# A graph attention layer on one core: only the flat branch weighed, the bias filled in by DMA, two more split groups per chunk

## The edit

Both branches of a target's sums were multiplied by their factors `ab` (two per target and head); now the steep one is left as it is and the flat one is multiplied by `flat_w`. The bias was added to `x` by VectorE; now the bias is loaded by DMA into the place of `x`, and GpSimd's queue issues a DMA that adds `x` onto it. Three finishing steps move forward by two groups. In each of the chunks 1 to 9, groups 14 and 20 are split too: 18 of 32 in place of 16.

```diff
     def split(c, g):
-        return 0 < c < LAST and g % 2 == 1
+        return 0 < c < LAST and (g % 2 == 1 or g in (14, 20))
...
-            sp.dma_start(bias_b[:], bias.rearrange("(a f) -> a f", a=1).to_broadcast([P, F])).then_inc(
-                bias_loaded, 16)
...
-            def load_x(c):
-                sp.dma_start(x_res[:, c % 2, 0:BLOCKS[c]], x_b[:, target_blocks(c)]).then_inc(
-                    xres_loaded[c % 2], 16)
+            def load_bias(c):
+                sp.dma_start(x_res[:, c % 2, 0:BLOCKS[c]],
+                             bias.rearrange("(a b f) -> a b f", a=1, b=1).to_broadcast([P, BLOCKS[c], F])).then_inc(
+                                 bias_loaded[c % 2], 16)
...
+            def add_x(c):
+                pool.wait_ge(bias_loaded[c % 2], 16 * (c // 2 + 1))
+                pool.dma_start(x_res[:, c % 2, 0:BLOCKS[c]], x_b[:, target_blocks(c)],
+                               accum_op=ALU.add).then_inc(xres_loaded[c % 2], 16)
...
             for u in range(NCH * UPC):
                 load_adj(u)
+                if u >= UPC and u % UPC == 2:
+                    add_x(u // UPC - 1)
...
+            add_x(LAST)
...
-            nc.scalar.activation(ab[:], ab_arg, ACT.Exp).then_inc(ab_ready, 1)
+            nc.scalar.activation(flat_w[:], flat_arg, ACT.Exp).then_inc(flat_w_ready, 1)
...
-            nc.vector.tensor_scalar(ab_arg[:, :, :, 0], d_th, 1.0 - SLOPE, 0.0, ALU.mult, ALU.min)
-            nc.vector.tensor_scalar(ab_arg[:, :, :, 1], d_th, SLOPE - 1.0, 0.0, ALU.mult, ALU.min).then_inc(
-                ab_args_ready, 1)
+            nc.vector.tensor_scalar(flat_arg, d_shift.rearrange("p h t -> p t h"), SLOPE - 1.0, 0.0, ALU.mult,
+                                    ALU.min).then_inc(flat_args_ready, 1)
...
             def weigh(c, js):
-                u = stage_raw[:, js.start * H * VA:js.stop * H * VA].rearrange("p (u k w) -> p u k w", k=2, w=W)
-                f = ab[:, MB * c + js.start:MB * c + js.stop].rearrange("p j h s -> p (j h s)").unsqueeze(2)
-                n = (js.stop - js.start) * H * 2
-                return nc.vector.tensor_tensor(u[:, :, 0], u[:, :, 0], f.to_broadcast([P, n, W]), ALU.mult)
+                f = flat_w[:, MB * c + js.start:MB * c + js.stop].unsqueeze(3)
+                return nc.vector.tensor_tensor(branch(js, 1), branch(js, 1),
+                                               f.to_broadcast([P, js.stop - js.start, H, W]), ALU.mult)
...
                 if g == 14:
+                    dve.wait_ge(divided, c + 1)
                     dve.wait_ge(xres_loaded[k], 16 * (c // 2 + 1))
-                    dve.wait_ge(bias_loaded, 16)
-                    add_bias(k, js).then_inc(x_biased, 1)
+                    add_residual(k, js).then_inc(y_ready, 1)
                 if g == 16:
-                    dve.wait_ge(divided, c + 1)
-                    dve.wait_ge(x_biased, c + 1)
-                    add_residual(k, js).then_inc(y_ready, 1)
-                if g == 18:
                     dve.wait_ge(y_ready, c + 1)
                     block_stats(k, js).then_inc(bn_done, 1)
-                if g == 20:
+                if g == 18:
                     dve.wait_ge(bn_done, c + 1)
                     block_means(js).then_inc(mv_ready, 1)
...
             dve.wait_ge(xres_loaded[k], 16 * (LAST // 2 + 1))
-            link(add_bias(k, slice(0, BLOCKS[LAST])))
```

More of the change, by code:

```diff
@@ L126, in gat_kernel @@
         s_steep = sb("s_steep", [P, NT, H], F32)
-        ab = sb("ab", [P, NT, H, 2], F32)
-        bias_b = sb("bias_b", [P, F], F32)
+        flat_w = sb("flat_w", [P, NT, H], F32)
         den_inv = sb("den_inv", [P, MB, H, 1], F32)
@@ L161, in gat_kernel @@
         d_shift = piece(NT * H).rearrange("p (h t) -> p h t", h=H)
-        ab_arg = piece(NT * H * 2).rearrange("p (t h s) -> p t h s", h=H, s=2)
+        flat_arg = piece(NT * H).rearrange("p (t h) -> p t h", h=H)
         p_exp = piece(NT * H).rearrange("p (t h) -> p t h", h=H)
@@ L173, in gat_kernel @@
         ones_set = sem("ones_set")
-        bias_loaded = sem("bias_loaded")
+        bias_loaded = [sem(f"bias_loaded{i}") for i in range(2)]
         att_proj = sem("att_proj")
@@ L194, in gat_kernel @@
         s_shifted = sem("s_shifted")
-        ab_args_ready = sem("ab_args_ready")
+        flat_args_ready = sem("flat_args_ready")
         exps_ready = sem("exps_ready")
-        ab_ready = sem("ab_ready")
+        flat_w_ready = sem("flat_w_ready")
         products_ready = sem("products_ready")
@@ L215, in gat_kernel @@
         den_inverted = sem("den_inverted")
-        x_biased = sem("x_biased")
         divided = sem("divided")
@@ L277, in load_scores @@
                     drow_loaded[c % 2], 16)
-            def load_x(c):
-                sp.dma_start(x_res[:, c % 2, 0:BLOCKS[c]], x_b[:, target_blocks(c)]).then_inc(
-                    xres_loaded[c % 2], 16)
+            def load_bias(c):
+                sp.dma_start(x_res[:, c % 2, 0:BLOCKS[c]],
+                             bias.rearrange("(a b f) -> a b f", a=1, b=1).to_broadcast([P, BLOCKS[c], F])).then_inc(
+                                 bias_loaded[c % 2], 16)
             sp.wait_ge(vals_ready, NP)
-            sp.wait_ge(ab_ready, 1)
+            sp.wait_ge(flat_w_ready, 1)
             load_scores(1)
-            load_x(0)
-            load_x(1)
+            load_bias(0)
+            load_bias(1)
             for c in range(NCH):
@@ L298, in _ @@
                         sp.wait_ge(out_stored, 16 * (c + 1))
-                        load_x(c + 2)
+                        load_bias(c + 2)
             for s, js in enumerate(sides(LAST)):
@@ L400, in _ @@
             nc.scalar.activation(q_exp, s_shift, ACT.Exp, scale=SLOPE).then_inc(exps_ready, 1)
-            act.wait_ge(ab_args_ready, 1)
-            nc.scalar.activation(ab[:], ab_arg, ACT.Exp).then_inc(ab_ready, 1)
+            act.wait_ge(flat_args_ready, 1)
+            nc.scalar.activation(flat_w[:], flat_arg, ACT.Exp).then_inc(flat_w_ready, 1)
             high_parts(0)
@@ L504, in _ @@
             link(nc.vector.tensor_tensor(d_shift, d_col, s_max[:].unsqueeze(2).to_broadcast([P, H, NT]), ALU.add))
-            d_th = d_shift.rearrange("p h t -> p t h")
-            nc.vector.tensor_scalar(ab_arg[:, :, :, 0], d_th, 1.0 - SLOPE, 0.0, ALU.mult, ALU.min)
-            nc.vector.tensor_scalar(ab_arg[:, :, :, 1], d_th, SLOPE - 1.0, 0.0, ALU.mult, ALU.min).then_inc(
-                ab_args_ready, 1)
+            nc.vector.tensor_scalar(flat_arg, d_shift.rearrange("p h t -> p t h"), SLOPE - 1.0, 0.0, ALU.mult,
+                                    ALU.min).then_inc(flat_args_ready, 1)
             def products(q):
@@ L603, in divide @@
                     z, z, den_inv[:, js].to_broadcast([P, js.stop - js.start, H, FO]), ALU.mult)
[L605 to L608, removed]
             def add_residual(k, js):
```

## The program it belongs to

```python
h_prime = (x @ weight.T).reshape(n, heads, f_out)
alpha_src = jnp.sum(h_prime * att_src, axis=-1)
alpha_dst = jnp.sum(h_prime * att_dst, axis=-1)
C = alpha_src[None, :, :] + alpha_dst[:, None, :]
adj_t = adj_matrix.T[..., None]
tau = adj_t * jnp.exp(jnp.maximum(0.2 * C, C))
att_weights = tau / jnp.sum(tau, axis=1, keepdims=True)
z = jnp.einsum('mnh,nhf->mhf', adj_t * att_weights, h_prime)
x = _layernorm(x + z.reshape(n, heads * f_out) + bias, axis=-1)
```

## Where the time went without the edit

| | |
|---|---|
| median of three runs | 1480.08 us (1479.43 to 1481.9) |
| the profiled execution, its time | 1476.78 us |
| its span in the profile | 1474.9 us |
| TensorE (PE) busy | 1419.1 us, 96% |
| VectorE (DVE) busy | 1418.8 us, 96% |
| ScalarE (ACT) busy | 1394.2 us, 95% |
| GpSimd (POOL) busy | 193.6 us, 13% |
| chain of work that ended last | PE 80%, ACT 11%, DVE 6%, issue 2% |

### Its profile

One profiled execution on the slowest core, in us unless ns is written; L12 is line 12 of the kernel. 1 busy time (PEld: TensorE's weight loads), 2 busy tenths in 40 slices (PEclk: granted clock), 3 DMA queues, 4 the chain that ended last, 5 costly groups with the idle time before them and its releaser, 6 DMA issues.

```text
span 1474.9 us, 54148 instructions
## 1 busy us (share of the span) xinstructions
PE 1419.1 (96%) x24716; PEld 1414.6 (96%) x24716; DVE 1418.8 (96%) x2035; ACT 1394.2 (95%) x1767; POOL 193.6 (13%) x209
## 2 busy tenths in 40 slices
PE   5699979999999999999999999999999999999996
PEld 5699979999999999999999999999999999999996
DVE  4999989998999999999999999999999999999897
ACT  3799999999999999999999999999999999999993
POOL 1000001210021121002102110210201021020120
PEclk9899999999999999999999999999999999999999
DMA  8554776587488649648874974876396477737642
GB/s 201 46 45 41 85 106 49 47 119 55 35 88 93 50 38 126 56 35 82 97 52 34 128 55 38 78 98 54 33 126 57 39 74 87 54 30 75 45 30 35
DMA packets 117513, 100.29 MB, mean 68 GB/s; under 512 B 3852, under 2 KB 111012, under 8 KB 117156
## 3 DMA queue, kind: packets, MB, share of 16 engines
q0 software_dynamic: 92928, 67.12, 57.9%
q1 hardware_dynamic: 24356, 29.70, 7.1%
HBM read 293.80 MB, written 4.34 MB: 202 GB/s over the span
## 4 chain that ended last, share of the span: by engine, by line
PE 80%; ACT 11%; DVE 6%; issue 2%; DMA 1%; SPq 0%; POOLq 0%; DVEq 0%; POOL 0%; ACTq 0%
PE psum L763 52%; PE psum L767 20%; ACT masks_raw L372 9%; PE psum L770 7%; DVE masks_raw L451 3%; DVE fin L520 1%; ACT vals_am L360 1%; DMA drow<-first_dst_scores_dram 1%; ACT vals_a L360 0%; PE psum L733 0%; DVE masks_raw L559 0%; DMA vals_am<-in_xT_dram 0%; ACT vals_am L350 0%; DVE fin L592 0%; DVE fin L585 0%
## 5 line engine op out<-in xcount | busy, mean ns | idle before, releaser
L763 PE MATMUL psum<-vals_am,masks_raw 128*128 128x132 f16 (+1 forms) x16384 | 1396.2, 217 | 33.3 <-DVE masks_raw L559 26.9
L372 ACT ACTIVATE masks_raw<-drow,s_steep 128x768 fp8e4<-128x768 f32 (+1 forms) x1639 | 1329.9, 907 | 8.9 <-PE psum L770 8.8
L763 PEld LDWEIGHTS psum<-vals_am,masks_raw 128*128 128x128 fp8e4 x16384 | 1007.4, 97 | 36.3 <-DVE masks_raw L559 18.2
L767 PE MATMUL psum<-vals_a,adj 128*128 128x198 f16 x4096 | 1011.3, 247 | 0.0
L451 DVE TENSOR_SCALAR masks_raw<-drow,s_neg 128x768 fp8e4<-128x768 f32 (+1 forms) x1177 | 644.9, 603 | 20.9 <-PE psum L770 17.9
L559 DVE TENSOR_TENSOR masks_raw<-masks_raw,adj 128x3072 uint16<-128x3072 uint16 (+1 forms) x352 | 597.6, 1698 | 8.2 <-issue 8.2
L770 PE MATMUL psum<-vals_a,adj 128*128 128x66 f16 x2368 | 459.7, 194 | 0.0
L767 PEld LDWEIGHTS psum<-vals_a,adj 128*128 128x128 fp8e4 x4096 | 402.5, 98 | 0.0
L770 PE MATMUL psum<-vals_a,flat 128*128 128x66 f16 x1728 | 334.9, 194 | 0.0
L321 POOL DMA_DIRECT2D adj<-in_adj_dram x176 | 144.3, 822 | 1036.3 <-PE psum L770 1017.7
L770 PEld LDWEIGHTS psum<-vals_a,adj 128*128 128x128 fp8e4 x2368 | 227.0, 96 | 0.0
(11 more groups left out here) (59 smaller groups left out, 154.3 us busy)
## 6 DMA issues: line engine op xcount, KB each, us to landing
adj<-in_adj_dram POOLq DMA_DIRECT2D x160, 384.0 KB, 7.6
drow<-dst_scores_dram SPq DMA_DIRECT2D x9, 1536.0 KB, 9.7
vals_am<-in_xT_dram SPq DMA_DIRECT2D x8, 512.0 KB, 5.2
adj<-in_adj_dram POOLq DMA_DIRECT2D x16, 256.0 KB, 6.1
fin<-in_x_dram SPq DMA_DIRECT2D x10, 384.0 KB, 7.2
out_dram<-fin SPq DMA_DIRECT2D x10, 384.0 KB, 4.9
drow<-first_dst_scores_dram SPq DMA_DIRECT2D x1, 1536.0 KB, 7.8
drow<-dst_scores_dram SPq DMA_DIRECT2D x1, 1024.0 KB, 9.7
```

Source lines behind the costliest of these rows:

```text
L372: last = nc.scalar.activation(masks[:, i % RING, h, t, 0:P * BLOCKS[c]], d[:, h], ACT.Sigmoid, scale=STEEP, bias=s_steep[:, n, h:h + 1], s ...
L763: nc.tensor.matmul(psum[:, bank, o:o + w], masks[:, i % RING, h, t, js], vals_am[:, n, h, 0:w], start=n == 0 and o == 0, stop=False, skip_ ...
L767: nc.tensor.matmul(o, a8, vals_a[:, n, 0:SIDE], start=False, stop=n == NT - 1, skip_group_check=True)
```

## On the chip

Slower: a run takes 1.5% more time than it did.

The changed kernel took 1499.83 us (median of four runs, 1497.59 to 1507.36) against 1479.76 us (four runs, 1479.38 to 1481.9) for the kernel before: a ratio of 1.0149, interval 1.0133 to 1.0164. It is slower by 20 us, and the forecast was a gain of 8.5 us. The profiled execution of the changed kernel is its longest, 1507.36 us with a span of 1505.6 us, so differences read from its trace (30.7 us of span) are larger than that of the medians.

The account below looks back on a forecast made before the run. TensorE was taken to bound the kernel from about 230 to 1390 us, VectorE the last 85 us. Gains of 6.8 + 1.85 + 0.4 + 0.2 = 9.2 us, less 0.7, gave 1471.6 us, between 1468 and 1476.

Parts of the forecast that it names:

- 9.2 us of gains on TensorE and VectorE: Whole kernel: splits 6.8, chunk 9's finishing 1.85, weighing behind the last sums 0.4 and set-up 0.2 us.
- less 0.7: Chunk 1: 0.7 us taken off the gains because ScalarE is still catching up there.
- The forecast that TensorE stays the limit because VectorE and ScalarE keep free time: About 230 to 1390 us: TensorE bounds; VectorE keeps near 1.4 us free, ScalarE about 1.2, down from 2.0.
- The way to the other side: Accumulating loads share DMA engines 69% busy, lengthen VectorE's and ScalarE's work 2.5 us a chunk; near 1484 us.
- The 3% given to "slower": Whole kernel: chance 0.03 of slower, beside 0.89 for faster by over 0.2% and 0.08 for within 0.2%.
- The splits, 6.8 us: TensorE, nine chunks: each further split group saves 0.38 us, two per chunk 0.76, together 6.8 us.
- the set-up: Set-up: a small VectorE operation and half an exponential fewer, under 0.5 us, entered in the sum as 0.2.
- half of the weighing in the last stretch: Last 85 us, VectorE setting the pace: half the weighing, about 0.9 us, within 1.85 us saved finishing chunk 9.
- the tail: End of the kernel: the weighing behind the last sums takes some 0.4 us less.

## Review

### Why the prediction was wrong

**The step that failed.** The forecast was 1471.6 us: 9.2 us of gains on TensorE and VectorE less 0.7. The change took 1499.83 us against 1479.76 before. The sum had no term for the new DMA that fills in the bias; it was put at nothing without a reason. That DMA cost 27.4 us: with everything of the change kept and only the bias taken from 128 different rows of DRAM, the kernel took 1472.46 us. (The kernel before was 1.1 us faster in that set of runs, so it may be 26 us.)

**What set the outcome.** The main cause is that bias load. It reads the same 512 bytes of DRAM 768 times per chunk, at about 70 pieces per us, where the plain load of `x` moved 525 packets in one us. Its pieces so run for 9.6 to 11.4 us per chunk in place of 1.6 to 3.8. While they run, the other queues hardly move: in five of eight broadcasts the first instruction packet of TensorE came over 7 us behind their start, and TensorE uses one up each 7.2 us. So TensorE, the engine that bounds the kernel, runs out of instructions nearly once per chunk. With `x` in place of the bias in that load (the bias left out) the kernel took 1473.82 us; with the broadcast kept and the accumulate removed it still took 1494.99 us. In the traces, TensorE's idle time between 230 and 1370 us is 0.2 us before, 21.1 us in the changed kernel and 1.0 us with the bias rows spread.

**Where the time went.** Between the profiled runs of the changed kernel (span 1505.6 us) and of the one with spread bias rows (1468.1 us) lie 37.5 us. Pauses over 0.4 us from 180 to 1370 us sum to 33.7 us in one and 9.8 us in the other, 23.9 us. The time at the lower clock level (1.2 GHz) behind them is 30.7 against 6.8 us, of which half is lost, 12.0 us. Together 35.9 us, so the mechanism covers nearly all of it.

**The forecast that TensorE stays the limit because VectorE and ScalarE keep free time.** It was right, and it missed the point: TensorE stayed the engine that ends last, but its own supply of instructions became what it waited for. The sum only listed work on the engines and left out what the engines are fed by. The profile before had the line that carries this (194 instruction packets, 3.18 MB) and DMA engines 69% busy, and neither entered a term. VectorE's free time itself was put too high, near 1.4 us per chunk: with the bias rows spread it was 0.3 us in a stretch of 130 us, as its compares took 625 ns in place of 616, which used up what it saved by no longer adding the bias. TensorE stayed the limit by a narrow margin.

**The way to the other side, accumulating loads that lengthen VectorE's and ScalarE's work by 2.5 us a chunk, at 1484 us.** It looked at the right half of the change and named the wrong carrier. VectorE's compares did become longer, by some 9 us in the whole run or 1 us per chunk, and its busy time came out at 1418.9 us against 1418.8, where the forecast had it lighter; ScalarE's did not (1393.8 against 1394.2). But with the bias rows spread the compares are just as long, and the kernel took 1472.46 us. The load to look at was the plain one in front; the accumulating one lands in 9.3 us when the broadcast is out of the way. The 3% given to "slower" rested on this reading alone, and was far too little for a change that puts a new transfer on DMA engines shared by everything.

**The splits, 6.8 us.** Their price per group was right: 2331 matmuls in 130 us against 2318 are 0.56%, or 6.6 us over the nine chunks. But with and without them, all else equal, the medians are 1473.09 and 1475.77 us, 2.7 us apart. In three later chunks TensorE got ahead only to wait for its instructions, 2.8 us in three pauses. The other 1 us is within what the medians can tell.

**The weighing and the set-up.** With the flat-only weighing alone the kernel took 1475.77 us against 1479.58 before, a gain of 3.8 us (interval 1.9 to 4.9), where the forecast's terms for it, half of the weighing in the last stretch, the tail and the set-up, come to 1.5 us. The size was a little low, the way right.

**The forecast as a whole.** 1471.6 us is close to what the change gives once its bias load is repaired (1472.46 us), but in part by luck: the splits were put 4 us too high and the weighing 2 us too low. Adding the bias by DMA gained nothing even then: with the bias added by VectorE, the weighing and the splits gave 1473.09 us. Of the miss of 28.2 us, 26 to 27 are the term that wasn't there.

### What to carry to other kernels

Give every new DMA a price by how long its pieces run, not by its bytes: 768 pieces out of one 512-byte place ran nearly four times as long as those of a plain load of the same size, and spreading the source over 128 rows once in the set-up removed that. Where an engine with a long unrolled program is the limit, its instruction packets come over the same DMA engines as the data. Here a load that ran for about 10 us, right behind another of 5 us, stalled it, and the sign was an idle time "issue" in the middle of a loop without waits, with the other engines waiting for it. The share of DMA time did not show the load that did it (it was 11% in one chunk and 101% in another); what the queues moved in a stretch, and what they didn't, showed it. A change with several parts should be tried part by part: here two parts gained 4 and 3 us, and a third hid both by losing 27 us.

### What the runs showed of the hardware that was not expected

- 768 pieces that all read the same 512 B of DRAM moved at about 70 per us, whether their records add up to 25 ns each (855 to 861 us), 135 ns (583 to 590 us) or 233 ns (720 to 726 us). With each of 128 rows read 6 times they took 27 ns each, and the load landed in 7.9 us in place of 15.1. 128 pieces of the same 512 B in the set-up of the kernel before were not slow, 24 ns each.
- During the broadcast the other queues stood nearly still: in 7 us there were 496 packets of it and none of the adjacency load issued at 584.40, nor of the instruction queue. The Trainium skill, "DMA: Bandwidth & Descriptors", section "Queues, rings and completion order", says that an engine goes round between the queues it has work for, and drains a whole packet of one, several descriptors, before it switches. A packet there is not the single piece that the profile counts as one. This trace shows both sides: from 594 to 600 us 551 packets of q0 and 465 of q1 moved side by side, and in the 7 us of the broadcast nothing but the broadcast. Whether the later transfers had reached the engines by then can't be seen in it.
- TensorE resumes 1.2 to 1.5 us after the end of the 16 KB packet that it was short of. The longest distance between two packets in the steady stretch was 11.2 us before, with a single pause of 0.44 us, and 16.1 us in the changed kernel, with one of 4.7 us.
- A pause of 4.7 us was followed by 6.8 us at the 1.2 GHz level, in which 54 matmuls were issued per 5 us in place of 91. The pause of 2.3 us at 325 us was followed by none.
- The two chained loads into the same place, the second of them accumulating and issued by GpSimd, came with VectorE compares of 624 to 625 ns in place of 614 to 618 ns (619 with the accumulate taken off). What lengthens them is open.
